# Feed-forward stage of a four-part convolution network: border memsets, interleaved contractions and ten constant matmuls

**Profiler page.** The page is one execution under the profiler, slowest core; times in us unless marked ns, Lnnn a source line. Parts: engine busy times, 40 slices in busy tenths (PEclk is TensorE's granted clock), DMA queues, the critical chain, the costliest instruction groups (busy, mean ns, idle before and its releaser), DMA issues. The chain is left out here.

```text
span 1824.7 us, 22178 instructions
## 1 busy us (share of the span) xinstructions
PE 1587.7 (87%) x7236; PEld 1244.4 (68%) x7236; DVE 1272.3 (70%) x1921; ACT 1029.5 (56%) x1590; POOL 999.6 (55%) x769
## 2 busy tenths in 40 slices
PE   7999998998999999899989999967798648777775
PEld 4888677897898889888978888845343225444442
DVE  4555586876776677677768758643576468999995
ACT  2222466666667567667667667731453655555554
POOL 3000368866874876587678657610395015655552
PEclk8555898998999899899989989988797558999988
DMA  3100000000000000000000000000000000000000
GB/s 62 23 0 0 1 1 1 1 1 14 1 1 14 1 1 1 14 1 1 1 14 1 1 14 1 1 13 0 0 1 1 0 0 1 1 1 0 1 1 26
DMA packets 7878, 9.85 MB, mean 5 GB/s; under 512 B 6224, under 2 KB 6496, under 8 KB 7264
## 3 DMA queue, kind: packets, MB, share of 16 engines
q1 hardware_dynamic: 7504, 7.01, 1.8%
q10 hardware_dynamic: 272, 1.55, 0.3%
HBM read 2.33 MB, written 1.18 MB: 2 GB/s over the span
## 5 line engine op out<-in xcount | busy, mean ns | idle before, releaser
L1160 POOL TENSOR_TENSOR hsum<-hsum,hi 128x768 f32<-128x768 f32 x252 | 463.1, 1838 | 117.7 <-ACT hi L945 86.1
L1071 DVE TENSOR_TENSOR lo<-PS,hi 128x768 fp32r<-128x768 f32 x324 | 308.3, 952 | 125.9 <-ACT hi L945 124.2
L1056 DVE TENSOR_REDUCE kmx<-PS 128x1 f32<-128x512 f32 (+1 forms) x540 | 331.8, 631 | 36.1 <-PE PS L775 32.5
L935 ACT ACTIVATE PS<-PS 128x768 f32<-128x768 f32 x324 | 258.6, 798 | 74.2 <-PE PS L802 74.1
L945 ACT CAST hi<-PS 128x768 fp32r<-128x768 f32 x324 | 259.1, 800 | 10.0
L801 PE MATMUL PS<-q_hl,k_hh 128*128 128x384 f32 x648 | 238.2, 368 | 27.7 <-DVE lo L1071 26.3
L1910 POOL TENSOR_TENSOR hc<-h,cs 128x768 f32<-128x768 f32 x96 | 175.3, 1826 | 132.0 <-DVE h L1871 126.7
L802 PE MATMUL PS<-q_hm,k_l 65*128 65x384 f32 x648 | 226.4, 349 | 0.0
L818 PE MATMUL PS<-hi,vw 128*128 128x384 f32 x648 | 225.7, 348 | 0.0
L819 PE MATMUL PS<-lo,vw 128*128 128x384 f32 x648 | 225.4, 348 | 0.0
L775 PE MATMUL PS<-k_hh,q_hl 128*128 128x512 f32 (+1 forms) x540 | 217.9, 404 | 2.8 <-DVE full L1110 2.1
(11 more groups left out here) (324 smaller groups left out, 2895.6 us busy)
## 6 DMA issues: line engine op xcount, KB each, us to landing
y<-y SPq DMA_DIRECT2D x6, 576.0 KB, 4.5
stream<-in_x ACTq DMA_DIRECT2D x1, 1152.0 KB
out<-res SPq DMA_DIRECT2D x3, 384.0 KB, 2.3
q<-qk_h SPq DMA_DIRECT2D x8, 45.6 KB
q<-qk_l SPq DMA_DIRECT2D x8, 45.6 KB
nat_conv<-in_L_conv_wc SPq DMA_DIRECT2D x2, 144.0 KB
k<-qk_h ACTq DMA_DIRECT2D x4, 45.6 KB
k<-qk_l ACTq DMA_DIRECT2D x4, 45.6 KB
```

The costliest lines, as they stand in the source:

```text
L935: act.activation(ps, ps, ACT.Exp).then_inc(S["pos"], 1)
L1056: dve.tensor_reduce(kmx[:, g % 2, t, w:w + 1], PS[:, bank(("key", g, j)), 0:min(512, N - 512 * w)], AX.X, ALU.max).then_inc(S["kred"], 1)
L1071: dve.tensor_tensor(lo[:, n % NLO, :, :], PS[:, BANK_S[n % 2]:BANK_S[n % 2] + 2, 0:CH], hi[:, n % NHI, :, :].bitcast(F32), ALU.subtract).t ...
L1160: pool.tensor_tensor(hsum[:, g % 2], before, hi[:, n % NHI].bitcast(F32), ALU.add).then_inc(S["acc"], 1)
```

**Old kernel.**

| | before |
|---|---|
| time, median of 3 (lowest to highest) | 1820.73 us (1816.75 to 1822.96) |
| the profiled execution's own time | 1826.48 us |
| its span | 1824.7 us |
| busy over the span: PE / DVE / ACT / POOL | 87% / 70% / 56% / 55% |
| mean granted TensorE clock over the span | 0.871 |
| feed-forward block, start to the next block's start | 1274.24 to 1400.80 us |
| GpSimd busy, 1310 to 1320 us | 9.12 of 10 us |
| granted clock 1280 to 1300 / 1300 to 1310 / 1310 to 1320 us | 0.76 / 0.50 / 0.98 |
| granted clock 1380 to 1390 / 1390 to 1400 / 1400 to 1410 / 1410 to 1420 us | 0.94 / 0.72 / 0.62 / 0.50 |
| memset of `hid` (GpSimd) | 6.35 us, at 1274.24 |
| memsets of `att` (GpSimd) | 2 x 2.19 us, at 227.5 |

**Reference program.**

```python
def _ffn(xn_nchw, w_in, w_dw, w_out):          # HID = 256, C = 64
    h1 = jnp.einsum('bchw,oc->bohw', xn_nchw, w_in[:, :, 0, 0])
    h2 = lax.conv_general_dilated(h1, w_dw, window_strides=(1, 1), padding=((1, 1), (1, 1)),
             dimension_numbers=('NCHW', 'OIHW', 'NCHW'), feature_group_count=HID)
    h3 = jax.nn.gelu(h2, approximate=False)
    return jnp.einsum('bchw,oc->bohw', h3, w_out[:, :, 0, 0])
...
xn2 = _layernorm(x_hwc, ln2_w, ln2_b).transpose(0, 3, 1, 2)
x = x + _ffn(xn2, w_in, w_dw, w_out)
```

**Modification.** The two memsets of `att` and the one of `hid` write the border alone (two rows and two columns) in place of the whole tile. Six matmuls of 512 columns with constant weights (`ident`), whose result nobody reads, are put behind the variance matmuls of the feed-forward's layer norm, and four more behind its last contraction. The contractions of the second image's chunks 0 to 2 are issued between the taps of the last tile, and VectorE's sums of chunks 0 and 1 between its work on that tile.

```diff
+HOLD_LN, HOLD_END = 6, 4
...
                 for b in range(B):
-                    pool.memset(att[b][:].bitcast(F32), 0.0)
+                    for edge in (0, A1 - 1):
+                        pool.memset(att[b][:, edge, :].bitcast(F32), 0.0)
+                        pool.memset(att[b][:, 1:A1 - 1, edge:edge + 1].bitcast(F32), 0.0)
...
-                pool.memset(hid[:], 0.0).then_inc(S["zero"], 1)
+                for edge in (0, A1 - 1):
+                    pool.memset(hid[:, :, edge, :], 0.0).then_inc(S["zero"], 1)
+                    pool.memset(hid[:, :, 1:A1 - 1, edge:edge + 1], 0.0).then_inc(S["zero"], 1)
...
                 ln.pe(pe)
+                for _ in range(HOLD_LN):
+                    pe.matmul(PS[:, 7, :], ident[:], stream[:, 0:512], start=True, stop=True)
...
                         if i == 2:
                             contract(0, c)
-                for c in range(NCH):
+                        if i == 3 and c >= 3:
+                            contract(1, c - 3)
+                for c in range(NCH - 3, NCH):
                     contract(1, c)
+                for _ in range(HOLD_END):
+                    pe.matmul(PS[:, 7, :], ident[:], act_h[:, 0, 0:512], start=True, stop=True)
...
-                act.wait_ge(S["zero"], 1)
+                act.wait_ge(S["zero"], 4)
...
                         if i == 3 and c == 0:
                             add(0, NCH - 1)
-                for c in range(NCH):
+                        if i == 3 and c >= 4:
+                            add(1, c - 4)
+                for c in range(NCH - 4, NCH):
                     add(1, c)
```

**After the run.** New time over old: 0.9945, so faster.

The changed kernel takes 1812.13 us (median of 22 executions) against 1820.31 us for the kernel before (22 executions). The ratio is 0.9945, with a 95% interval of 0.9926 to 0.9963: about 10 us faster, between 7 and 13; the two medians lie 8.2 us apart. The forecast was 1820 us with a range down to 1813. One execution of the changed kernel took 3487 us and is left out of the ratio (the median is that of all 22).

The account below looks back on a forecast made before the run. GpSimd's pace, about 3.5 us per chunk from 1306.85 us, was taken to bound the feed-forward. Start -0.7, tail +1.3 and projections -0.8 summed to about 0 to -1 us: 1820 us, range 1813 to 1825.

Parts of the forecast that it names:

- The step that failed: Memsets of hid and att: writing less saves 0 us, as hid's ends long before the first copy and att's meet no waiter.
- the 0.7 us: Start of GpSimd's stretch: the clock falls again near 1300 us in the expansions, so only 0.7 us is won.
- 0.85: Layer norm: six constant matmuls at 0.85 us each end near 1296.7 us, before the first expansion needs TensorE.
- 2.7: Expansions 2 to 5: at full clock, some 0.7 for 1.28 us per chunk, GpSimd would start 2.7 us earlier.
- 1.3 us later: Block's end: with four constant matmuls adding 3.4 us on TensorE, the next block starts 1.3 us later.
- contractions ending 1.5 us earlier: Tail after GpSimd's end: three chunks remain to contract instead of four, so contraction ends 1.5 us earlier.
- gave back 0.8 us: Next block's projections: one or two more may run at full clock and give back 0.8 us.
- 64-row matmuls don't raise the clock: TensorE: matmuls of 64 rows never raised the clock, 13.76 us of them staying at half, so it should fall again.
- The forecast's rival of 1813 us: Expansions and twelve projections: constant matmuls keep the clock up, 2.7 and some 6 us won, less 1; over 0.3% faster: 0.22.

**Why the prediction was wrong.**

The measured time lies 0.9 us below the range of 1813 to 1825 us, and the kernel moved by about 10 us where 0 to 1 was forecast.

**The step that failed: "the smaller memsets save nothing, the one of hid ends long before the first copy".** It looked only for who waits for the memset's semaphore. In the kernel before, GpSimd's whole memset of `hid` (6.35 us) started 0.04 us ahead of VectorE's six `tensor_scalar` for the diagonal weights. One of them lasted 6383 ns where their median is 275. Behind them stands VectorE's whole layer norm, so GpSimd's first product of the convolution (its first tap) came 7.5 us late: 5.6 us of hold (7.23 less 1.59) and 1.9 us of half clock that followed on TensorE's 6.23 us of idleness. This is the main cause of the gain. With the border memset of `hid` as the only change to the kernel before, the kernel took 0.9963 of the time before (0.9939 to 0.9986; 6.7 us), and the stretch to the first tap fell from 32.57 to 25.05 us. With the whole memset put back into the changed kernel the 6383 ns were back, and the stretch was 30.70 us; with the same memset issued behind VectorE's six instructions they were gone, and the stretch was 23.92 us. Both signs stood in the trace of the kernel before: six records that took 7.23 us for work on 128x128 tiles, and 6.23 us of TensorE's idleness released by VectorE in the means. The Trainium skill, SBUF — State Buffer, section "Who interferes with whom", says that VectorE and GpSimd share a pair of ports under an exclusive lock, and that `tensor_scalar` between SBUF tiles can need it, in a mode that takes both of VectorE's port pairs, while an instruction with one SBUF input outside such modes does not. The 6383 ns agree with that, and so do the layer norm's differences against PSUM, which kept their 0.55 us inside the memset. That a lock is what held the instruction is not shown by itself: the runs show that the two met and what it cost.

**The clock in the expansions: it fell again as forecast, but the 0.7 us didn't come.** With the six constant matmuls behind the variances the first two expansions of the feed-forward did run at full clock, 1.52 us for 2.90. That bought nothing, as ScalarE, which copies them, was still writing the layer norm's result. The rest took 6.73 us for 6.74, and from the variances' end to GpSimd's first tap it stayed at 15.22 us. Two figures of the forecast don't follow from its rows either: the variances' pace (4.76 us for six) scaled to 512 columns gives 1.06 us for each constant matmul and not 0.85 (0.89 measured), and four expansions at 0.7 in place of 1.28 us give 2.3 us and not 2.7. What the six constant matmuls may give lies later, in GpSimd's 24 chunks: the changed kernel took 84.38 us for them, and 86.41 with the six left out. With the border memset alone these chunks took 86.75 us for 84.17, so that in this execution 4.9 of the 7.5 us were left.

**The tail, from GpSimd's end to the next block's start: near in this execution.** 1.3 us later was forecast, 1.8 measured (11.60 us for 9.78). Its terms: the four constant matmuls cost 3.0 us (11.60 with them, 8.59 without), and the interleaving gave 1.2 (8.59 for 9.78) where contractions ending 1.5 us earlier were forecast. Where the contractions kept the clock it gave more: alone it shortened the tail by 2.9 us.

**The projections: the size was off, and the reason given for it doesn't hold.** The forecast gave back 0.8 us; the profiled execution gave 5.3 us (9.92 for 15.26). These are the next block's first matmuls, timed from its start to the twelfth copy of one by ScalarE. The argument was that 64-row matmuls don't raise the clock, so it must fall under them. They did not raise it in any trace, but here they kept it: 8.12 us of them at full clock. Whether they do varies. With the four matmuls the projections ended after 9.92, 9.92, 9.92 and 14.19 us, without them after 15.26, 15.27, 14.19 and 9.92. That leans towards the matmuls helping, but four executions on either side, among kernels that differ in more than this, don't show it. As they cost 3.0 us each time, they would have to save the clock's 5.3 us in more than half of the executions to pay. The times show no gain from them: without them the kernel took 0.9935 of the time before (0.9905 to 0.9966), with them 0.9945 (0.9926 to 0.9963). The Trainium skill, TensorE: Matmul & The Clock Gate, Part 1, describes the activity monitor behind the clock as running free of the kernel and its effect as varying from run to run; the 9.92 and 14.19 us of kernels with the same instructions in this stretch agree.

**What adds up.** By time, the border memset alone gave 6.7 us (2.5 to 11) and the interleaving alone 4.4 us (1 to 8): 11.1 together, against 10.0 measured for the whole change (7 to 13). The constant matmuls need not be called on for any of it, though with intervals this wide a few us of theirs, either way, can't be excluded. The forecast's rival of 1813 us was within a microsecond of the result, for the most part by luck: it had the constant matmuls keep the clock through the expansions (2.7 us) and the projections (6 us), with nothing from the memset. The expansions gave nothing, and the projections kept the clock in one execution without the four matmuls too. What stays open is whether the two sets of them, each with a cost or a gain of 2 to 5 us that depends on the execution, are worth anything on average.

**What to carry to other kernels.**

Before a memset or copy of GpSimd is called free because nobody waits for it, look at what VectorE does in the same microseconds. Here a `tensor_scalar` whose longest instance was 20 times its median, and as long as GpSimd's instruction beside it, was a wait that no view listed as one. Write only what must be written, or issue it behind VectorE's short run of such instructions: here both removed the 6383 ns. Matmuls that only keep the clock up should be timed against leaving them out, and weighed over many executions; one profile of a kernel may show a clock that the next one does not.

**What the runs showed of the hardware.**

- VectorE's `tensor_scalar` from SBUF to SBUF (128x128, 0.27 us) lasted 6383 ns beside a GpSimd memset of 128x7500 (6.35 us) in all three kernels in which the two met, to the nanosecond; in the kernel with that memset issued later, differences with one operand in PSUM (0.55 us) and the first transposes out of PSUM (1.23 us for two) were not held by it.
- Border memsets of 128x150 and 128x144 (0.22 to 0.51 us) lengthened it a little too: 685 to 689 ns at most in four kernels, and 1.59 us for the group, for 1.27 with no memset beside it.
- TensorE under continuous matmuls of 64 rows stayed at whichever clock it had: 8.12 or 8.13 us for 24 records in four executions, 13.76 us in two. In two more (12.68 us) it fell on the way, so even that isn't certain.
- 2.02 or 2.03 us of idleness ahead of the last contractions left them at full clock in three kernels (4.05 or 4.06 us for 12 records), and 2.02 to 2.04 us put them partly at half clock in three others (5.75 us).
